# Warm-up on ones, a 128-row selection, and LoRA products of two tiles from stacked high and low parts

**Profiler page.** How to read it: one execution, slowest core, us unless ns; L and a number is a source line. 1 busy time by engine, 2 the same in 40 slices (tenths; PEclk the granted TensorE clock), 3 DMA queues, 4 the chain that set the end, 5 groups by cost and what they waited for, 6 DMA issues and landing times.

```text
span 79.4 us, 1126 instructions
## 1 busy us (share of the span) xinstructions
PE 75.2 (95%) x386; PEld 60.8 (77%) x386; DVE 53.6 (68%) x150; ACT 46.4 (58%) x71; POOL 4.1 (5%) x13
## 2 busy tenths in 40 slices
PE   2999999999999999999999999999999999999960
PEld 2951999994999996588487888887888878888950
DVE  4576999999999856999895899948898202000000
ACT  1932996898289888598308997219863333311330
POOL 5400000021000002000002000020000000000000
PEclk9999999999999999999999999999999999999998
DMA  1799999990000000003330203330305131233041
GB/s 24 176 294 395 396 390 382 387 380 20 8 0 0 0 0 0 0 0 132 132 132 8 101 31 136 132 132 0 132 0 192 72 132 71 69 132 132 22 177 66
DMA packets 5526, 9.90 MB, mean 125 GB/s; under 512 B 656, under 2 KB 944, under 8 KB 5520
## 3 DMA queue, kind: packets, MB, share of 16 engines
q1 hardware_dynamic: 5328, 9.77, 34.1%
q10 hardware_dynamic: 192, 0.06, 0.3%
HBM read 5.63 MB, written 4.19 MB: 124 GB/s over the span
## 4 chain that ended last, share of the span: by engine, by line
PE 95%; POOL 1%; issue 1%; ACT 0%; POOLq 0%
PE ps L460 56%; PE ps L431 19%; PE ps L414 6%; PE ps L404 5%; PE ps L438 4%; PE ps L482 3%; PE ps L449 2%; ACT x_sb L397 0%; POOL ident L242 0%; POOL ident L240 0%; POOLq L242 0%; POOLq L736 0%
## 5 line engine op out<-in xcount | busy, mean ns | idle before, releaser
L460 PE MATMUL ps<-z_lo,m_hi 128*128 128x512 f32 (+1 forms) x68 | 17.8, 384 | 0.0
L460 PE MATMUL ps<-z_hi,m_lo 128*128 128x512 f32 (+1 forms) x68 | 17.7, 381 | 0.0
L460 PE MATMUL ps<-z_hi,m_hi 128*128 128x512 f32 (+1 forms) x68 | 17.4, 377 | 0.0
L431 PEld LDWEIGHTS ps<-blocks,x_sb 128*128 128x128 f32 x128 | 16.0, 201 | 1.1 <-issue 0.8
L431 PE MATMUL ps<-blocks,x_sb 128*128 128x128 f32 x128 | 16.3, 284 | 0.0
L367 ACT ACTIVATE x_sb<-ps 128x512 f32<-128x512 f32 x15 | 8.8, 589 | 12.6 <-PE ps L460 12.6
L460 PEld LDWEIGHTS ps<-z_lo,m_hi 128*128 128x128 f32 x68 | 12.0, 188 | 4.1 <-issue 1.5
L460 PEld LDWEIGHTS ps<-z_hi,m_hi 128*128 128x128 f32 x68 | 12.4, 188 | 2.4
L460 PEld LDWEIGHTS ps<-z_hi,m_lo 128*128 128x128 f32 x68 | 12.1, 188 | 2.2
L679 DVE SCALAR_TENSOR_TENSOR jump<-norm,top,lift 128x512 f32<-128x512 f32 x18 | 12.7, 747 | 1.5 <-ACT lift L357 1.3
L357 ACT ACTIVATE lift<-jump,top_step 128x512 f32<-128x512 f32 x18 | 12.2, 720 | 1.7 <-DVE jump L679 1.7
(11 more groups left out here) (77 smaller groups left out, 58.7 us busy)
## 6 DMA issues: line engine op xcount, KB each, us to landing
x_sb<-in_x SPq DMA_DIRECT2D x8, 512.0 KB, 7.7
out<-x_sb SPq DMA_DIRECT2D x15, 256.0 KB, 2.4
w_sb<-in_weight SPq DMA_DIRECT2D x4, 256.0 KB, 7.5
lora_sb<-in_lora SPq DMA_DIRECT2D x1, 256.0 KB, 4.0
out<-x_sb SPq DMA_DIRECT2D x2, 128.0 KB, 1.9
halves<-in_experts SPq DMA_DIRECT2D x1, 64.0 KB, 2.1
levels_sb<-in_levels ACTq DMA_DIRECT2D x1, 40.0 KB, 2.0
tok_sb<-in_tokens ACTq DMA_DIRECT2D x1, 16.0 KB, 2.2
```

The lines of the kernel that those rows point to most:

```text
L431: last = nc.tensor.matmul(z_bank(r)[:, g], x_sb[:, r, g * P:(g + 1) * P], blocks[:, r], start=(g == 0), stop=False, skip_group_check=True)
L460: last = nc.tensor.matmul(dst, mm[:, u, g * P:(g + 1) * P], zz[:, g, n_cols], start=(k == 0), stop=(k == 3 * G - 1))
```

**Starting point.**

| | us |
|---|---|
| median of three runs | 82.17 |
| lowest and highest | 81.27, 82.44 |
| the profiled execution | 81.18 |
| its span, from the first to the last instruction | 79.4 |
| PE busy | 75.2 (95% of the span) |
| DVE busy | 53.6 (68%) |
| ACT busy | 46.4 (58%) |
| POOL busy | 4.1 (5%) |

**Computes.**

```python
lora_delta = lora_B @ lora_A * (32.0 / 64.0)          # rank 64, 512 x 512
scale = exp(scale_log)                                 # one per row and group of 128
normalized = (weight + lora_delta).reshape(O, I // 128, 128) / scale
quantized = cb[searchsorted((cb[:-1] + cb[1:]) * 0.5, normalized)]
w_eff = (quantized * scale).reshape(O, I) + lora_delta
x = x + x @ w_eff.T
x = x + einsum('bct,bcd->bdt', x, weights[token])      # 64 batches, 32 x 32 each
```

**Modification.** The six dummies at the start work on `warm_w`, a 128x128 tile of ones that DVE sets with its first instruction, and wait for that in place of the identity. The two dummies after `lora(0)` are taken out; a wait for the identity stands in their place. `chosen` and `halves` grow from 34 to 128 rows. DVE clears the unused ones, with three more clearing instructions in all (counting the one for the ones), and the pick runs on 128 rows.

For tiles 2 and 3 the LoRA product is made in fp32r. `lora_sb` has the LoRA operands twice, in rows 0 to 63 and again in rows 64 to 127, by a second transfer that SP issues ahead of x's last piece. ACT rounds both factors in two copies, one behind `low_z(3)` and one behind `low_z(4)` (`la_hi`, and all rows of `lbt_hi_lo`). DVE subtracts (`split_lora`): `la_lo` on all rows, and on the lower rows of `lbt_hi_lo` its low part. This stands at the head of `low_and_fix(1)`, inside the quantization of tile 1. A product of 128 rows then sums the high and the low part of B with one part of A, so two products of 512 columns make what one float32 product made.

```diff
--- before.py
+++ after.py
@@ -32,8 +32,8 @@
 NB = 4
 N_OUT = OC * NB
 WARM_UP = 6
-KEEP_WARM = 2
 EARLY_RT = 4
+HP = P // 2
 CHAINS = 2
 DEPTH = SLOTS // CHAINS
 ACT_LOW = PAIRS - 2
@@ -63,7 +63,10 @@
 
         x_sb = sb("x_sb", [P, RT, T])
         w_sb = sb("w_sb", [P, OC, T])
-        lora_sb = sb("lora_sb", [R, T + O])
+        lora_sb = sb("lora_sb", [2 * R, T + O])
+        la_hi = sb("la_hi", [2 * R, T], F32R)
+        la_lo = sb("la_lo", [2 * R, T], F32R)
+        lbt_hi_lo = sb("lbt_hi_lo", [2 * R, O], F32R)
         levels_sb = sb("levels_sb", [P, OC * G + L])
         la_sb = lora_sb[:, 0:T]
         lbt_sb = lora_sb[:, T:T + O]
@@ -71,8 +74,9 @@
         cb_raw = levels_sb[:, OC * G:OC * G + L]
         tok_sb = sb("tok_sb", [KINDS, P], I32)
         kind_no = sb("kind_no", [KINDS, P], I32)
-        chosen = sb("chosen", [KINDS + 2, P])
-        halves = sb("halves", [KINDS + 2, HD * C])
+        chosen = sb("chosen", [P, P])
+        halves = sb("halves", [P, HD * C])
+        warm_w = sb("warm_w", [P, P])
         turned_pick = sb("turned_pick", [P, HD, 2, RT])
         blocks = sb("blocks", [P, RT, P])
         ident = sb("ident", [P, P])
@@ -128,12 +132,17 @@
         ps = ctx.enter_context(nc.psum_tensor("ps", [P, N_BANKS, T], F32))
 
         lora_in = sem("lora_in")
+        lora_again_in = sem("lora_again_in")
+        lora_hi_ready = sem("lora_hi_ready")
+        lora_lo_ready = sem("lora_lo_ready")
         levels_in = sem("levels_in")
         tok_in = sem("tok_in")
         w_in = [sem(f"w_in{u}") for u in range(OC)]
         x_in = [sem(f"x_in{i}") for i in range(PAIRS)]
         experts_in = sem("experts_in")
+        warm_ready = sem("warm_ready")
         last_rows_clear = sem("last_rows_clear")
+        unused_rows_clear = sem("unused_rows_clear")
         kinds_numbered = sem("kinds_numbered")
         diagonal_ready = sem("diagonal_ready")
         chosen_ready = sem("chosen_ready")
@@ -203,7 +212,7 @@
         @block.sync
         def _(sp):
             sp.dma_start(halves[0:KINDS], experts).then_inc(experts_in, 16)
-            sp.dma_start(lora_sb[:], lora).then_inc(lora_in, 16)
+            sp.dma_start(lora_sb[0:R], lora).then_inc(lora_in, 16)
 
             def load_x(i):
                 sp.dma_start(x_sb[:, 2 * i:2 * i + 2], x_rows[:, 2 * i:2 * i + 2]).then_inc(x_in[i], 16)
@@ -222,6 +231,7 @@
             load_w(3)
             load_x(5)
             load_x(6)
+            sp.dma_start(lora_sb[R:2 * R], lora).then_inc(lora_again_in, 16)
             load_x(7)
 
             for n in range(N_OUT - 1):
@@ -247,13 +257,13 @@
             pool.wait_ge(ident_ready, 1)
             pool.wait_ge(kinds_numbered, 1)
             pool.wait_ge(last_rows_clear, 2)
-            nc.gpsimd.affine_select(out=chosen[KINDS:].rearrange("k (q h r) -> k q h r", q=PB, h=2),
-                                    in_=chosen[KINDS:].rearrange("k (q h r) -> k q h r", q=PB, h=2),
+            nc.gpsimd.affine_select(out=chosen[KINDS:KINDS + 2].rearrange("k (q h r) -> k q h r", q=PB, h=2),
+                                    in_=chosen[KINDS:KINDS + 2].rearrange("k (q h r) -> k q h r", q=PB, h=2),
                                     compare_op=ALU.not_equal, fill=1.0, base=0,
                                     pattern=[[0, PB], [-1, 2], [0, RT]], channel_multiplier=1
                                     ).then_inc(diagonal_ready, 1)
-            nc.gpsimd.affine_select(out=halves[KINDS:].rearrange("k (d c) -> k d c", c=C),
-                                    in_=halves[KINDS:].rearrange("k (d c) -> k d c", c=C),
+            nc.gpsimd.affine_select(out=halves[KINDS:KINDS + 2].rearrange("k (d c) -> k d c", c=C),
+                                    in_=halves[KINDS:KINDS + 2].rearrange("k (d c) -> k d c", c=C),
                                     compare_op=ALU.not_equal, fill=1.0, base=0,
                                     pattern=[[1, HD], [-1, C]], channel_multiplier=HD).then_inc(diagonal_ready, 1)
             pool.wait_ge(diagonal_ready, 2)
@@ -370,6 +380,12 @@
                 high_z(p)
                 if p > 0:
                     low_z(p - 1)
+                if p == 4:
+                    act.wait_ge(lora_in, 16)
+                    act.wait_ge(lora_again_in, 16)
+                    nc.scalar.activation(la_hi[:], la_sb, ACT.Copy).then_inc(lora_hi_ready, 1)
+                if p == 5:
+                    nc.scalar.activation(lbt_hi_lo[:], lbt_sb, ACT.Copy).then_inc(lora_hi_ready, 1)
             high_m(0)
             high_z(PAIRS - 1)
             lift_chains(1, 1)
@@ -399,20 +415,25 @@
 
         @block.tensor
         def _(pe):
-            def keep_warm(n):
-                for _ in range(n):
-                    nc.tensor.matmul(ps[:, FIRST_Z_BANK, 0:P], ident[:], ident[:], start=True, stop=True)
-
-            pe.wait_ge(ident_ready, 1)
-            keep_warm(WARM_UP)
+            pe.wait_ge(warm_ready, 1)
+            for _ in range(WARM_UP):
+                nc.tensor.matmul(ps[:, FIRST_Z_BANK, 0:P], warm_w[:], warm_w[:], start=True, stop=True)
 
             def lora(u):
                 if u == 2:
                     pe.wait_ge(fixed_made, 2)
                 if u == 3:
                     pe.wait_ge(last_z_lo_ready, 2)
-                nc.tensor.matmul(ps[:, LORA_BANKS[u]], lbt_sb[:, u * P:(u + 1) * P], la_sb, start=True, stop=True
-                                 ).then_inc(lora_ready, 1)
+                if u < 2:
+                    nc.tensor.matmul(ps[:, LORA_BANKS[u]], lbt_sb[0:R, u * P:(u + 1) * P], la_sb[0:R],
+                                     start=True, stop=True).then_inc(lora_ready, 1)
+                else:
+                    pe.wait_ge(lora_hi_ready, 2)
+                    pe.wait_ge(lora_lo_ready, 2)
+                    nc.tensor.matmul(ps[:, LORA_BANKS[u]], lbt_hi_lo[:, u * P:(u + 1) * P], la_lo[:],
+                                     start=True, stop=False)
+                    nc.tensor.matmul(ps[:, LORA_BANKS[u]], lbt_hi_lo[:, u * P:(u + 1) * P], la_hi[:],
+                                     start=False, stop=True).then_inc(lora_ready, 1)
 
             def make_z(p):
                 pe.wait_ge(x_in[p], 16)
@@ -477,12 +498,13 @@
                 accumulate(out_bank(n), u, slice(b * T, (b + 1) * T), u + 1 if turns else None)
 
             pe.wait_ge(diagonal_ready, 2)
+            pe.wait_ge(unused_rows_clear, 2)
             pe.wait_ge(experts_in, 16)
             pe.wait_ge(chosen_ready, 1)
             nc.tensor.matmul(ps[:, PICK_BANK], chosen[:], halves[:], start=True, stop=True).then_inc(pick_ready, 1)
             pe.wait_ge(lora_in, 16)
             lora(0)
-            keep_warm(KEEP_WARM)
+            pe.wait_ge(ident_ready, 1)
             pe.wait_ge(minus_ready, 1)
             for p in range(PAIRS):
                 make_z(p)
@@ -514,8 +536,11 @@
 
             V = nc.vector
 
-            V.memset(chosen[KINDS:], 0.0).then_inc(last_rows_clear, 1)
-            V.memset(halves[KINDS:], 0.0).then_inc(last_rows_clear, 1)
+            V.memset(warm_w[:], 1.0).then_inc(warm_ready, 1)
+            V.memset(chosen[KINDS:HP], 0.0).then_inc(last_rows_clear, 1)
+            V.memset(halves[KINDS:HP], 0.0).then_inc(last_rows_clear, 1)
+            V.memset(chosen[HP:], 0.0).then_inc(unused_rows_clear, 1)
+            V.memset(halves[HP:], 0.0).then_inc(unused_rows_clear, 1)
             V.memset(blocks[:, early], 0.0).then_inc(blocks_clear, 1)
             dve.wait_ge(kinds_numbered, 1)
             dve.wait_ge(tok_in, 16)
@@ -693,7 +718,16 @@
             add_lora(1)
             normalize(1)
 
+            low_rows = slice(R, 2 * R)
+
+            def split_lora():
+                dve.wait_ge(lora_hi_ready, 2)
+                V.tensor_tensor(la_lo[:], la_sb, la_hi[:].bitcast(F32), ALU.subtract).then_inc(lora_lo_ready, 1)
+                V.tensor_tensor(lbt_hi_lo[low_rows], lbt_sb[low_rows], lbt_hi_lo[low_rows].bitcast(F32),
+                                ALU.subtract).then_inc(lora_lo_ready, 1)
+
             def low_and_fix(u):
+                split_lora()
                 low_m(u - 1)
                 make_fixed(u)
 
```

**After the run.** New time over old: 0.964, so faster.

The changed kernel takes 78.94 us (median of four executions, 78.61 to 78.95); the kernel before took 81.72 beside it (81.26 to 82.44). The ratio is 0.964, with a 95% interval of 0.955 to 0.973. The profiled execution took 78.95 us with a span of 77.1 (81.18 and 79.4 before). Executions of the kernel before fall into groups, and the four beside the change hold none of its best: of 49 in all, 17 took 79.88 to 80.47 us, and against those the change gains some 1.2 us.

What follows compares the result with a forecast made beforehand. TensorE's own sequence and its waits were taken as the bound. 1.2 + 1.6 - 0.35 - 0.1 = 2.35 us off the profiled 81.18 gives 78.8; with 0.4 of the median's excess kept, 79.2 us, range 78.2 to 80.6.

Steps and rivals of the forecast that it cites:

- case E: Clock up by the start of z; PE then waits for ACT's high part until 12.38 us; gain 1.2 us; chance 0.40.
- gain of the start: At the end of z's first four row tiles: earlier dummies, two dummies gone, clock up by z's start; 1.2 us.
- LoRA 2 and 3, saved together: LoRA of tiles 2 and 3: two fp32r products replace each float32 product, saving 0.81 us each, 1.6 us together.
- wait for the high part of m 0: Ahead of product 0: ACT's two copies make this part late, so PE waits some 0.35 us, bounds 0.1 to 0.6.
- wait at turn 1: Turn 1: DVE's split makes eff 1 about 0.3 us late; price 0.1 us, bounds 0 to 0.5.
- EE: Clock up before the pick ends; turn bound by DVE, ACT's high part ends at 11.97; gain 1.6 us; chance 0.13.
- L: Clock up only at 10.7 us as before; first four row tiles end at 12.9; gain 0.7 us; chance 0.27.
- The price on ACT: The split's two 128x512 copies on ACT, each priced by the high part of m at 0.61 us, some 0.5 start to start.
- the last step, from the profiled execution to the median: The median before stood 0.99 us above the profiled execution; 0.4 of it was kept, moving 78.8 to 79.2 us.
- The rival in which the pause lets the clock fall back: Without the two dummies behind LoRA 0 the clock stays low well into z; 81.2 to 84 us; chance 0.08.
- The rival in which the LoRA gain turns into a wait at turn 1: DVE's split and chain set turn 1, so the 1.6 us go; 80.3 us, up to 81.3; chance 0.12.

Runs made afterwards that it cites:

- the early copies: Changed kernel with the second LoRA transfer two pieces of x earlier and both ACT copies behind low_z(2): median 79.05 us, changed kernel beside it 78.90.
- the first trace on zeros: First profiled execution of the changed kernel with the dummies' tile set to zeros, pick on 128 rows; ten executions of that kernel: median 79.10 us.
- the lifts first: As the early copies, DVE keeping the split, with ACT's first lifts of tile 1 ahead of the high part of z 7: median 78.79 us.
- the LoRA part alone: Changed kernel with the start of the kernel before put back, fp32r products and split kept: median 80.37 us against 81.43 for the kernel before.
- the POOL split: As the early copies, with the split's subtractions on POOL and ACT's first lifts of tile 1 ahead of the high part of z 7: 79.52 us.

**Why the prediction was right.**

The forecast was 79.2 us, 78.2 to 80.6; it took 78.94. By its sum this is case E, with these terms in the execution of the result:

| step | forecast | measured |
|---|---|---|
| dummies start | 1.04 | 1.06 |
| pick | 3.97 to 5.97 | 3.98 to 5.70 |
| pick turned by DVE from | 6.01 | 5.73 |
| z begins | 7.73 | 7.56 |
| `less_high(0)`, behind ACT | 12.4 | 12.12 |
| gain of the start | 1.2 | 1.20 (15.84 - 14.64) |
| LoRA 2 and 3, saved together | 1.6 | 1.64 |
| wait for the high part of m 0 | 0.35 | 0.32 |
| wait at turn 1 | 0.1 | 0.19 |
| sum | 2.35 | 2.28 |

That the gain of the start fits to the hundredth is luck: it hides two errors of 0.27 us. The pick was forecast at 2.00 us on the chain and took 1.72. The clock is not the reason, since it takes 1.71 in the early copies too, where LoRA 0 behind it takes the 2.00 of the lower level; the rows of before (2.00 on 34 rows, 1.71 on 64) are no separate prices: only the sum of pick and LoRA 0, 3.71 us, is the same in both. So turn and blocks came earlier than in E, and `less_high(0)` began 1.47 us earlier. But it takes 0.73 us now in place of 0.47, as PE comes to it from a wait (0.47 in the traces without one), and that gave 0.26 back.

With `less_high(0)` at 12.12 the execution lies between E (12.4) and EE (12.0). The changed kernel's second trace is EE: the turn at 5.58 where 5.6 was forecast, `less_high(0)` at 11.93, 1.66 us earlier in place of 1.6. It took 78.68 us where EE's sum gave 78.4; the longer `less_high(0)`, which no case had, costs it 0.26 too. EE was given 0.13. Two slips in the working change nothing: z's stretch at the lower level is 1.44 us in one sum and 1.35 in the next, and the times of L and E lie 0.4 us apart, not 0.5.

The LoRA term: from the start of product 0 to turn 1 it was 39.44 + 2.05 - 28.79 = 12.70 us and is 38.97 - 27.74 = 11.23, and product 0 holds 0.17 more (3.03 against 2.86), so 1.64 us went, 0.82 for each. That the products behind a float32 product pay too is confirmed: 24 now take 5.46 us, 0.228 each, and 8 take 1.83. The price on ACT was read off the high part of m at 0.61 us and measured 0.63; on DVE 0.69 each, as forecast. Product 0's wait is 0.15 by its later start and 0.17 inside it. It is shown to be the copies' place: with the copies moved it is gone. The wait at turn 1 was sized by DVE being 0.3 us late, at 0.1; it came out at 0.19. That it is a wait for eff 1 is shown: turn 1 ends 0.38 or 0.39 us behind eff 1 in the changed kernel, the early copies and the first trace on zeros, where eff 1 ends at 39.22, 39.42 and 39.67.

Wrong was the last step, from the profiled execution to the median. I kept 0.4 us of the 0.99 by which the median of before stood above its profiled execution. Nothing was kept: the changed kernel's median is its profiled execution. The 0.99 fits a later clock, as supposed, but that isn't shown: the 49 executions of before fall into 17 under 80.5 us, 14 from 80.7 to 81.5 and 18 from 82.0, and only the middle group has a trace. The changed start leaves one of ten out of its best group.

The choice of E over L rested on no row, and the text said so. The table of operands now supports it: undoing both changes brings back times near L's (a median of 79.9, where L gave 80.2). It is not more than that. In single executions with ones and 128 rows (the early copies, the lifts first) the clock still came up late, and there `less_high(0)` began at 12.89 and 12.90, which is L's 12.9. So L, E and EE are all cases of the same start. How often each comes is told by the times alone: of the changed kernel's ten, seven lie at 78.87 to 78.95 like the execution of the result, two at 78.61 and 78.68 like the second trace.

The rule of the Trainium skill, "TensorE: Matmul & The Clock Gate", section "What's actually happening", which goes by how busy the engine has been and names neither rows nor values, is not borne out in that plain form: two kernels with the same instructions, measured side by side, differ by 1.0 us in the median with the values and rows alone (78.90 against 79.89). The rival in which the pause lets the clock fall back was given 0.08. The fall exists, shown by the granted clock of 0.50 behind a pause of 1.47 us, but it was sized too high: the clock was back by 10.9 us and not after 14.6, and the worst execution of the changed kernel, at 79.92 us and a mean granted clock of 0.978, lost 1.0 us.

The rival in which the LoRA gain turns into a wait at turn 1 fell: turn 1 waits 0.19 us in the changed kernel, and with the LoRA part alone it takes 0.44 us and waits for nothing.

**What to carry to other kernels.**

Price a float32 product with what stands behind it: two fp32r products on stacked high and low rows were 0.8 us cheaper each, 0.2 of it in the products that follow; of the 1.64 us together 1.08 were left behind the waits that the split brought, 1.30 where PE came later (the LoRA part alone). Put the copies that prepare such operands where their engine already waits, and look for the next operation without slack behind them, here the high part of m. When executions of one kernel differ by 1 or 2 us, read the first records of each engine before comparing medians: a change of the start can remove the bad executions and leave the best as they were.

**What the runs showed of the hardware.**

The clock of TensorE came up in the traced execution of the kernel before only after nine busy microseconds. Which operands the dummies and the pick had changed how often an execution was slow (eight of twelve against one of ten above 79.4 us), although the dummies took 2.93 us in each trace; that it does so through the clock is argued from the times, and why operands should count stays open. The clock also fell back within a start, after 1.47 us without work, and then stayed at the lower level from 7.4 to about 10.8 us while PE was busy. It did so too in the POOL split, with no pause over 0.78 us, and did not in the changed kernel's second trace with pauses of 0.62 and 0.56, so the length of the pause alone doesn't tell it. The granted clock reads 1.00 in the first microseconds even where the records run at the lower level: in the early-copies execution LoRA 0 took 2.00 us there.

The rows of a float32 product cost nothing here: pick and LoRA 0 together took 2.00 + 1.71 = 3.71 us at the lower level on 34 rows, and 1.71 + 2.00 = 3.71 us on 128 rows in the early-copies kernel.
